# MLP rounds of a fused transformer block: GpSimd's third powers, its b2 addition and Scalar's second tanh change places

### What is the reference?

```python
h = _ln(x, ln2_w, ln2_b)
kf = jnp.square(jax.nn.relu(h @ Wk_f.T))
x = x + jax.nn.sigmoid(h @ Wr_f.T) * (kf @ Wv_f.T)      # end of the attention block
h = h + x                                               # outer residual
...
xq = clip_round(layernorm(h) / mean(alpha_a1))          # ffn, 4-bit activations
x1 = gelu(xq @ wq1.T * alpha_w1 * mean(alpha_a1) + b1)
hq = clip_round(clip(x1, -10, 10) / mean(alpha_a2))
h = h + (hq @ wq2.T * alpha_w2 * mean(alpha_a2) + b2)
```

### Which lines change?

On GpSimd the old `powers3` is split. `powers3(now)` runs in the round in which the statistics are made, ahead of `finish(last)`; it used to run at the head of the next round, behind that `finish`. `add_b2` keeps its place at the head of the next round. `finish(last)` runs in every round that has a `last`, so the special case at the end goes. On Scalar the tanh of the second tile of the gate is issued ahead of `high_half(then)`; in rounds whose `now` has four tiles, `hidden` of pair 0 stays ahead of `high_half` and that of pair 1 behind it. No arithmetic is added or dropped.

```diff
--- before.py
+++ after.py
@@ -484,7 +484,7 @@
                 for q in range(s.nt):
                     nc.gpsimd.tensor_tensor(tile(hid, s.tile + q), tile(hid, s.tile + q), tile(x1, s.tile + q), ALU.add).then_inc(hx_ready, 1)
 
-            def powers3(s, end):
+            def powers3(s):
                 rs = rs2[:, 1, 0, 0:s.nt]
                 hold(pool, stats3_ready, s.n + 1)
                 nc.gpsimd.tensor_scalar(rs, mv2[:, 1, 0:s.nt, 1], EPS, None, ALU.add).then_inc(power3_step, 1)
@@ -492,8 +492,8 @@
                 nc.gpsimd.tensor_tensor(rs, rs, minus_half[:, 0:s.nt], ALU.pow).then_inc(power3_step, 1)
                 hold(pool, power3_step, s.n * 2 + 2)
                 nc.gpsimd.tensor_scalar(rs, rs, aq[:, 1:2], None, ALU.mult).then_inc(powers3_ready, 1)
-                if end:
-                    finish(mlp(B - 2, PAIRS - 1, 0))
+
+            def add_b2(s):
                 hold(pool, xs_ready, s.before + s.nt)
                 for q in range(s.nt):
                     nc.gpsimd.tensor_tensor(tile(hid, s.tile + q), tile(hid, s.tile + q), b2s[:], ALU.add).then_inc(h3b_ready, 1)
@@ -509,16 +509,17 @@
                 nc.gpsimd.tensor_tensor(kf[:, g, 0:s.nw], kf[:, g, 0:s.nw], kf[:, g, 0:s.nw], ALU.mult).then_inc(kf_ready, 1)
 
             def round_of(now, last, then):
-                end = not (now or then)
                 if last:
-                    powers3(last, end)
+                    add_b2(last)
                 if now:
                     for g in POOL_SQUARES:
                         square(now, g)
                 if then:
                     powers2(then)
                     add_x2(then)
-                if last and (then or end):
+                if now:
+                    powers3(now)
+                if last:
                     finish(last)
 
             pool.wait_ge(constants_ready, 1)
@@ -1181,10 +1182,10 @@
                 for q in range(QT):
                     if now and q < now.nt:
                         gate(now, q)
+                    if then and q == int(bool(now) and now.nt > 1):
+                        high_half(then, halves2, z2_ready, z2_turned, hi2_ready)
                     if last and q < G // 2:
                         hidden(last, q)
-                    if then and q == 0:
-                        high_half(then, halves2, z2_ready, z2_turned, hi2_ready)
                 if then:
                     take_turned(then, mlp_z16[then.par], z2_turned, z16b_ready)
```

### What does the profiler show before the change?

How to read it: one execution, slowest core, us unless ns; L and a number is a source line. 1 busy time by engine, 2 the same in 40 slices (tenths; PEclk the granted TensorE clock), 3 DMA queues, 4 the chain that set the end, 5 groups by cost and what they waited for, 6 DMA issues and landing times.

```text
span 489.8 us, 6913 instructions
## 1 busy us (share of the span) xinstructions
PE 393.8 (80%) x2243; PEld 280.1 (57%) x2243; DVE 375.3 (77%) x892; ACT 203.5 (42%) x319; POOL 158.6 (32%) x209
## 2 busy tenths in 40 slices
PE   5889999467766678769758989889898898998853
PEld 4464444245544556527535858658587585874712
DVE  4848985699999999967764878768678687767552
ACT  1354554723322322232245355536445264455332
POOL 3507230000000000302424438374573746736131
PEclk9979999968999999979987999989989899898976
DMA  8700000000000000130001000000000101000000
GB/s 328 212 28 0 2 1 0 1 0 0 2 0 0 0 1 1 39 131 0 3 0 33 0 9 2 0 32 3 32 0 0 32 0 34 0 4 30 2 32 32
DMA packets 10603, 12.57 MB, mean 26 GB/s; under 512 B 720, under 2 KB 9296, under 8 KB 10576
## 3 DMA queue, kind: packets, MB, share of 16 engines
q1 hardware_dynamic: 9712, 9.77, 6.3%
q10 hardware_dynamic: 864, 2.47, 1.3%
HBM read 8.99 MB, written 3.24 MB: 25 GB/s over the span
## 4 chain that ended last, share of the span: by engine, by line
PE 39%; DVE 35%; issue 13%; POOL 7%; DMA 2%; ACT 2%; SPq 0%; POOLq 0%; DVEq 0%; ACTq 0%
PE psum L1245 16%; PE psum L1364 8%; DVE arena L748 6%; DVE arena L749 5%; PE psum L1320 3%; DMA hid<-txt 2%; POOL hid L505 2%; PE psum L1321 2%; DVE z L614 2%; DVE arena L900 2%; PE psum L1391 2%; PE psum L1392 2%; POOL rs L492 2%; DVE arena L745 2%; PE psum L1368 2%
## 5 line engine op out<-in xcount | busy, mean ns | idle before, releaser
L1364 PE MATMUL psum<-vf_w,arena 128*128 128x192 f32 x396 | 71.1, 329 | 7.7 <-DVE arena L879 7.0
L1364 PEld LDWEIGHTS psum<-vf_w,arena 128*128 128x128 f32 x396 | 64.1, 190 | 10.7 <-DVE arena L879 8.3
L1293 PE MATMUL psum<-arena,kvr_w 128*128 128x264 f32 x96 | 32.9, 426 | 35.7 <-DVE arena L765 35.6
L1167 ACT ACTIVATE arena<-psum,col,scale 128x512 f32<-128x512 f32 (+1 forms) x54 | 35.9, 744 | 59.2 <-PE psum L1392 58.8
L479 POOL TENSOR_SCALAR rs<-mv 128x4 f32<-128x4 f32 (+1 forms) x9 | 4.0, 448 | 152.7 <-DVE mv L549 152.7
L1156 ACT ACTIVATE arena<-psum,bias 128x512 f32<-128x512 f32 (+1 forms) x54 | 34.9, 652 | 33.1 <-PE psum L1245 33.1
L505 POOL TENSOR_TENSOR hid<-hid,arena 128x192 f32<-128x192 f32 (+1 forms) x33 | 23.4, 736 | 76.7 <-DVE arena L969 76.7
L1293 PEld LDWEIGHTS psum<-arena,kvr_w 128*128 128x128 f32 x96 | 17.1, 197 | 46.5 <-DVE arena L765 33.9
L1245 PE MATMUL psum<-z,kf_w 128*128 128x512 f16 x150 | 36.0, 402 | 1.6 <-ACT z L1042 1.6
L1245 PE MATMUL psum<-z,kvr_w 128*128 128x512 f16 (+3 forms) x165 | 31.6, 348 | 2.9 <-ACT z L1042 1.7
L499 POOL TENSOR_TENSOR hid<-hid,b2s 128x192 f32<-128x192 f32 (+1 forms) x33 | 28.7, 897 | 11.3 <-DVE arena L900 11.3
(11 more groups left out here) (189 smaller groups left out, 898.8 us busy)
## 6 DMA issues: line engine op xcount, KB each, us to landing
hid<-txt SPq DMA_DIRECT2D x8, 384.0 KB, 3.8
out<-hid SPq DMA_DIRECT2D x8, 384.0 KB, 2.6
arena<-kf_src ACTq DMA_DIRECT2D x1, 768.0 KB, 7.1
arena<-w SPq DMA_DIRECT2D x1, 768.0 KB, 6.0
arena<-rows SPq DMA_DIRECT2D x1, 672.0 KB, 4.5
arena<-attn_w ACTq DMA_DIRECT2D x1, 576.0 KB, 4.7
arena<-tok_w SPq DMA_DIRECT2D x1, 576.0 KB, 9.9
vf_w<-vf_src ACTq DMA_DIRECT2D x1, 576.0 KB, 10.7
```

Of the source, the lines that this page charges most:

```text
L1167: A.activation(ge[:, g, 0:s.nw], bank[UP_BANK[g]][:, 0:s.nw], ACT.Gelu, bias=b1s[:, g:g + 1], scale=scale1[:, g:g + 1]).then_inc(gelu_read ...
L1293: pe.matmul(dst[:, cols], own_w[kind(j)], own[:, cols], start=True, stop=False)
L1364: pe.matmul(ps[:, 0:C], kf[:, g, cols], vf_w[:, g], start=g == 0, stop=g == G - 1)
```

### How long did it take before?

| what | value |
|---|---|
| device time, median of 3 runs | 491.75 us (491.63 to 493.87) |
| profiled execution, its own time | 491.54 us |
| span of the profile | 489.8 us |
| PE busy | 393.8 us (80%) |
| DVE (Vector) busy | 375.3 us (77%) |
| ACT (Scalar) busy | 203.5 us (42%) |
| POOL (GpSimd) busy | 158.6 us (32%) |
| mean granted TensorE clock | 0.929 |

### Faster or slower?

Run time went down by 4.6%.

The kernel after takes 470.13 us (median of 4 runs, 469.72 to 471.13) against 492.81 us before (median of 4): a ratio of 0.9539, with a 95% interval of 0.9516 to 0.9562.

What follows compares the result with a forecast made beforehand. TensorE was taken to set the pace in the MLP rounds. Gains of 5.2 + 0.5 + 5.5 + 6 = 17 us of 491.75, less 1 us for friction, gave 475.5 us, range 470.5 to 482.5.

Steps and rivals of the forecast that it cites:

- both waits: TensorE in the MLP rounds waiting for Vector's rounding of x (6.8 us winnable) and for the gate product (7.0 us).
- the reason given for the low clock: TensorE's pause before turn_x is followed by 3.70 us at clock 0.54; without that pause the clock should hold.
- The pause before the transposes of x: TensorE waits for Vector's rounding of x; powers first wins 1.3 us in each of four rounds, 5.2 us.
- The round after the full ones: Fifth round: the same wait for Vector's rounding of x, with 0.5 us to be won.
- the clock term: Low clock behind the stop before turn_x: 1.7 us each, up to 6.8 us over four rounds, counted as 5.5.
- the 1 us taken off for friction: Deduction of 1 us from the summed gain, chiefly for GpSimd's squares behind the b2 additions.
- wait for the gate product: With tanh ahead of the z copy on Scalar, Vector's product follows z about 1.0 us sooner, six times: 6 us.

### Why was the prediction too small?

The direction was right, and so were both waits as causes; the reason given for the low clock was half right, and four of the five terms were too small or cut down without need. The forecast was a gain of some 16 us (475.5 us), the measured one 22.7 us (470.13 against 492.81 us). "GpSimd's half" below is the third powers put ahead of the bulk additions, "Scalar's half" the second tanh put ahead of the copy of z. A "low stretch" is a part of a round in which the granted clock is near 0.5.

**The steps that failed.** Two terms of the sum miss by 2.0 us each. The pause before the transposes of x was put at 1.3 us a round, 5.2 us, and was worth 7.2 us. The round after the full ones was put at 0.5 us and gave 2.5 us: a wait of `up` and a low stretch there had been put at nothing. The cut of the clock term from 6.8 to 5.5 us (it gave 6.6) and the 1 us taken off for friction (it was nothing) are the rest. Together with the gate's 0.3 us these make up the 6.4 us by which the gain was underrated. (The kernel before measured 1.1 us more than the 491.75 us from which the forecast was counted; as much was lost again ahead of these rounds.)

| term | forecast | by the lengths of rounds |
|---|---|---|
| pause before the transposes of x, four full rounds | 5.2 us | 7.2 us |
| slow matmuls at a lowered clock, the same rounds | 5.5 us | 6.6 us |
| wait for the gate product | 6 us | 6.3 us |
| the round after them | 0.5 us | 2.5 us |
| taken off for friction | -1 us | 0 |
| all parts ahead of this, later in this execution | none | -1.1 us |
| what follows the round after | none | 0.1 us |

The clock is 1.65 us for each of four rounds: the round of sample 4 took 30.82 us in the kernel before, with a low stretch, and 29.17 us without one, both pauses being there, in a kernel that had extra matmuls in the pauses of the other three full rounds. The gate is the difference between the rounds with GpSimd's half alone and with both halves, 5.0 us, and 1.3 us in the round ahead of them. The pause before the transposes is what is left of the 18.8 us that the four rounds lost: 18.8 - 6.6 - 5.0 = 7.2, to rounding, and the rounds with Scalar's half alone, at full clock, are 1.8 to 2.0 us longer than those of the kernel after, which differ in GpSimd's order only. To rounding, the terms add up to the 21.6 us by which the spans differ.

**Main cause.** TensorE sets the pace of these rounds. Before, it stood idle for 1.5 to 1.8 us in each of four full rounds until Vector had rounded x, because GpSimd made the third powers behind four additions, and for 1.1 to 1.6 us in five rounds for a gate product, because Scalar's tanh stood behind a copy. The change takes both pauses out: PE's idle time in the four full rounds fell from 11.4 us to nothing. Each half removes its own wait: GpSimd's alone brought the kernel from 492.46 to 476.23 us, Scalar's alone to 479.66 us. In rounds that are 18.8 us shorter in all, 6.6 us come on top of the pauses because the granted clock rose from 0.94 to 1.00. A full round went from 30.5 to 25.85 us, and 25.85 us of that is TensorE at work.

**The pause before the transposes.** The prediction gave 0.2 to 0.5 us of it back in each round, because Vector's quantization would be slowed by GpSimd's additions beside it. It was slowed just so, from 1.25 to 2.33 us. The Trainium skill, in "GPSIMD Engine Reference", section 1 "Specifications", says that the two engines share their SBUF interfaces, with contention for Vector's instructions in a 2-port mode or with two SBUF inputs. The 1.25 against 2.33 us agree with a contention; which of the two conditions holds, no run here shows. But the quantization also began 3.0 us sooner after the statistics (2.5 instead of 5.55 us) and not 2.7 us, so that, less the 1.1 us given back, the rounding came 1.95 us sooner, where the prediction's own numbers give 1.6 us. That covers the wait of 1.5 us in that round: the rounding ended 0.34 us ahead of TensorE, and no such wait is left in any full round. The gain in the round length was 1.8 to 2.0 us a round: the 1.5 to 1.8 us of idleness, and 0.2 us more, which is also the difference in TensorE's busy time (26.02 against 25.85 us in rounds at full clock). A delay inside the chain counts only as far as the chain ends after the engine that waits for it. The 1 us for friction fell away for the same reason: in the last full round GpSimd's two squares ended by 404.2, before `gated_out` began at 405.4.

**The clock term, its size.** The prediction took 1.7 us per round from one stretch at a granted clock of 0.54, and then counted 5.5 of the 6.8 us. The stretch was priced right: 1.65 us a round, 6.6 us. The cut to 5.5 us, for which no reason was given, was the error. That there were four such stretches to win back is luck of the trace it was read from: the same order started 1.7 us later had three.

**The clock term, its reason.** The prediction tied the low clock to the pause before the transposes, and thus all of it to GpSimd's half. That is only half right. With GpSimd's half alone the kernel takes 476.23 us and has a clock of 1.00 in all four rounds, gate waits and all: without this pause there is no low stretch in a full round. But with Scalar's half alone, the pauses of 1.5 to 1.8 us untouched, it takes 479.66 us, and three of the four rounds are at 1.00. A single shift of 1.7 us ahead of these rounds, both pauses left in, freed the first of them of its low stretch (28.87 instead of 30.50 us) and left the next three low; a shift of 0.9 us freed the first and the fourth; the same 1.7 us added to Scalar's half brought a low stretch into its first round, which had none.

So in the full rounds every low stretch stands behind such a pause, but a pause of the same length between the same instructions may have none behind it. What changed with the shifts is the moment of the pauses, and this is the likely cause. It is not fully shown: each of these kernels has one trace, and executions of one and the same kernel differ too (488.67 to 494.57 us with the shift of 0.9 us, 491.5 to 494.6 us for the kernel before). Whether a low stretch brings on the next is open as well: in the traces of the kernel before and its two shifted forms a low round was followed by a low one in six of seven cases, but so was a clean one, in both cases there are; and with Scalar's half and the shift a low round was followed by two clean ones. The Trainium skill says, in "TensorE: Matmul & The Clock Gate", section "What's actually happening", that the window of the monitor behind the gate is free-running, and that "the same kernel measures 6, 11, or 14 cold-MMs depending on the HAM phase at kernel start". "Cold-MMs" are matmuls at the lower clock, "HAM" is that monitor, and the page means the first matmuls of a kernel; a phase in the middle of one is carried over from it here. The shifts agree in kind: the same work, begun 0.9 or 1.7 us later, got low stretches in other rounds.

**The halves don't add up.** Alone they win 16.2 and 12.8 us, together 22.7: they overlap by 6.3 us, because both count the same low clock. With Scalar's half alone three of the four full rounds had no low stretch (5.0 us), nor had the round after them (1.2 us); with GpSimd's half alone none had one. The forecast's sum was safe from this only because it counted the clock once.

**The round after the full ones.** The prediction gave the fifth round 0.5 us for the wait before the transposes, which is only 0.23 us there in the trace. It overlooked that `up` then waits 1.25 us for Vector's copy of the transposed x, and that a low stretch follows: from these transposes to the gate's first product took 6.94 us at a mean clock of 0.75. Afterwards it took 4.84 us at 1.00, the wait being 0.84 us. With Scalar's half alone, the waits as before, it took 5.76 us at 1.00. So of these 2.1 us some 1.2 are the clock and 0.9 the waits. This low stretch has no long pause before the transposes ahead of it, only the pause behind them, so the prediction's tie between the two fails here too.

**What stays open.** No run says what rule the clock follows, only that a pause of the same length beside the same work was followed by a low stretch in some rounds and not in others. More traces of one kernel would tell how much of this is the shift and how much differs between executions.

### What carries over to other kernels?

Where several engines take turns, look for small work that another engine waits for (here 1.8 us of third powers for 128x4 values) behind bulk work that nobody waits for yet, and put it first; before subtracting for what runs beside it, ask whether the chain still ends before its consumer is free. Price a clock loss by the length of like rounds at the two clocks, and sweep every round for it, the odd last one too. A gain or loss of clock behind a pause that stays in place can be an accident of the moment: shift the rounds by a microsecond or two, and look at several executions, before it is credited to an edit. The surest gain here is that of the order in which the pause is gone: its full rounds are at 1.00.

### What did the runs show of the hardware?

- A pause of TensorE of 1.8 us followed by eight small transposes was met by a granted clock of 1.00 for the whole round in one kernel, and in another by one of 0.56 over the 3.5 us from 355.50 to 359.00 us, with the same instructions in that round. In the traces of kernels that began these rounds 0.9 or 1.7 us later, the low stretches stood in other rounds.
- A low stretch lengthened its round by some 1.65 us (28.87 us to 30.50, 29.17 us to 30.82).
- The same 4 tensor_scalar instructions of 128x192 f32 on Vector took 1.25 us alone and 2.33 us beside GpSimd's tensor_tensor additions.
